# Weighted expert rows, accumulating gathers and a one-scan ranking in a two-layer attention and mixture-of-experts kernel

## Chip, cores and metric

The kernel runs on one NeuronCore of a Trainium2 chip. The metric is the device time of one launch in microseconds (us), taken as the median of several executions. Lower is better.

## What is computed

Two layers work on 16 sequences of 256 tokens with 128 features in float32. Each layer normalises x and adds an attention branch and a mixture-of-experts branch to it:

```python
x = L0_attn_x                                   # (16, 256, 128)
xn = layernorm(x)
x = x + L0_attention(xn)                        # 16 heads of 8, full softmax
      + L0_block(xn)                            # attention again (other weights), h = xn + att,
                                                # then h + moe(layernorm(h)): 8 experts, top 2, F = 512
xn = layernorm(x)
x = x + L1_attention(xn)                        # 16 heads of 64, causal; only the diagonal of the
                                                # softmax weighs the values ('bhmm,bhmv->bhmv')
      + L1_moe(xn)                              # 16 experts, top 2, F = 256, capacity 640 per expert
# moe, per token: sum over its two experts of weight * expert(token)
# weights L0: the two softmax shares, scaled to sum 1
# weights L1: sigmoid(logit) / (sum of the two + 1e-6); a token beyond an expert's capacity counts 0
```

## The kernel before

Every engine has one program written out by hand, and semaphores join them. The 4096 tokens are 32 tiles of 128. X holds the residual in SBUF (tile t is `X[:, t, :]`), XN and YN hold normalised rows, HB holds the inner residual of layer 0 and later other things.

The order of the work on TensorE (PE) is this.

- Set-up, then layer 0's attention as 32 jobs, one for each pair of a sequence and an attention: jobs 0 to 15 belong to the block's attention, 16 to 31 to the plain one. A job has eight units. In a unit PE computes scores of job n+2 (L1446), transposed scores of job n (L1466) and the values (L1481), VectorE (DVE) takes the maxima for job n+2 (L890), and ScalarE (ACT) computes the exponentials (L600). ACT copies the finished context of job n-1 (`ctxT`, L634) in the first unit of job n. GpSimd (POOL) splits the queries and keys of job n+3 into a high and a low part (`split`, L453 and L455), and SyncE (SP) sends them to the row tiles (`rows<-nat`, L275). PE needs the rows of job n+3 at the start of job n+1.
- Between jobs 16 and 17, `route(0)` computes the logits of layer 0's experts. In jobs 17 to 19 DVE runs `ranking(0)`: a chain of small operations, each waiting for the one before. It finds the top two experts of every token, ranks the tokens in each expert and writes the slots `slot_to` and `slot_from`. `next(chain)` runs a given number of its steps in each unit.
- POOL scatters the rows YN to the DRAM table xg0: 64 indirect DMAs (L433) in blocks between the splits of jobs 23 to 28.
- After job 25 come the 40 expert steps of layer 0 (`experts`), 256 slots each. SP loads slots and weights (L310 to L316) and stores results to yg0 (L323). DVE adds the second bias while it takes the result out of PSUM (L1013).
- Jobs 26 to 31 follow. POOL gathers the results with 64 indirect DMAs (L442) into 16 buffers in HB, and DVE multiplies each with its weight and adds it to X (`combine`, L1037). `added_by(v)` says how many are added by unit v, counted from job 26. When both of a tile's rows are in, DVE takes the tile's statistics (L801). The normalisation of layer 1 is taken in parts: tiles 0 to 15 and 16 to 23 by ACT (`norm_x`, L561) and 24 to 31 by DVE (L1327).
- Layer 1's attention is 64 cycles of four heads. In a cycle DVE does two maxima (L1244, L1249), eight products with the diagonal (L1258) and one weighting (L1276). Cycles 0 to 6 also carry the logits of layer 1's router (`ROUTE_AT`), and DVE runs `ranking(1)`, six steps a cycle, from cycle 8 (`RANK_FROM`). POOL scatters XN (L433 again).
- After cycle 35 come the 16 experts of layer 1 (L1851, L1864), then cycles 36 to 63. In them POOL gathers 64 times and DVE adds with `collect` (L1297), while `add_y` (L1286) adds the attention result of a tile to X. SP writes X out in five parts.

## Time and profile before

| | |
|---|---|
| median of 3 runs | 1315.04 us (1306.58 to 1315.99) |
| the profiled execution | 1310.91 us |
| its span, first to last instruction | 1308.7 us |
| mean granted TensorE clock | 0.903 of full |
| PE busy | 1193.2 us, 91% |
| DVE busy | 847.4 us, 65% |
| ACT busy | 786.0 us, 60% |
| POOL busy | 388.1 us, 30% |

The span is the part that the profile resolves. The profiled execution is 2.2 us longer than its span, and 4.1 us below the median. A share of busy time is an average over all stages, so it doesn't say what a stage waits for; that is read in stretches of the span. PE's matmuls are pipelined and their ends are modelled: a PE that is 100% busy at a low clock is not at its peak.

### The profile page before, as it was taken

Reading aid. Unit: us, or ns where it says so; the run is one execution under the profiler, and the core shown is the slowest. Engines: PE = TensorE matmul, PEld = TensorE weight load, DVE = VectorE, ACT = ScalarE, POOL = GpSimd, SP = SyncE. Lnnn points to the kernel's source line nnn. Section 1 sums busy time; section 2 is a strip of 40 time slices with the busy share of each in tenths; the row PEclk is TensorE's granted clock in tenths of the full one; section 3 lists DMA queues with packets and bytes.
Section 4 is the critical chain, followed back from the end, with each engine's and each line's share of the span. In section 5 each row is a group of like instructions: output and inputs, shape, how many; then the busy total and the mean of one; then the engine's idle time right before and its main releaser. Section 6 shows DMA issues by size and latency. Waiting matters only on the chain.

```text
span 1308.7 us, 27190 instructions
## 1 busy us (share of the span) xinstructions
PE 1193.2 (91%) x9525; PEld 862.2 (66%) x9525; DVE 847.4 (65%) x2313; ACT 786.0 (60%) x1883; POOL 388.1 (30%) x435
## 2 busy tenths in 40 slices
PE   3899999999999887999988987778999899999998
PEld 2455555556645546998954456656888677788886
DVE  6767777766688761222268536689878533589986
ACT  3667677666347653343355667546888622488885
POOL 6113222235016774000067500000773000354410
PEclk9579999979569988999987568888999899999999
DMA  5113332111014425776723100000112056211110
GB/s 144 70 65 145 134 115 83 51 50 50 26 42 145 128 71 170 200 203 202 195 78 93 43 9 2 1 1 1 52 53 64 19 168 168 81 40 46 46 32 17
DMA packets 129100, 107.99 MB, mean 83 GB/s; under 512 B 19248, under 2 KB 112992, under 8 KB 128992
## 3 DMA queue, kind: packets, MB, share of 16 engines
q1 hardware_dynamic: 116912, 79.02, 20.4%
q0 software_dynamic: 11072, 27.28, 6.4%
q8 instruction: 66, 1.08, 0.3%
q10 hardware_dynamic: 1008, 0.26, 0.1%
q14 instruction: 42, 0.34, 0.1%
HBM read 49.38 MB, written 31.46 MB: 62 GB/s over the span
## 4 chain that ended last, share of the span: by engine, by line
PE 61%; DVE 13%; SPq 7%; issue 7%; POOL 6%; ACT 4%; DMA 1%; DVEq 0%; ACTq 0%; POOLq 0%
PE ps L1481 8%; PE ps L1768 6%; PE ps L1466 6%; DVE negm L890 5%; PE ps L1795 4%; PE ps L1830 4%; PE ps L1446 4%; POOL xg L433 4%; PE ps L1864 3%; PE ps L1809 3%; PE ps L1425 3%; PE ps L1851 3%; PE ps L1780 3%; SPq L319 2%; PE ps L1816 2%
## 5 line engine op out<-in xcount | busy, mean ns | idle before, releaser
L890 DVE TENSOR_REDUCE negm<-ps 128x4 f32<-128x1024 f32 x256 | 311.3, 1221 | 118.7 <-PE ps L1446 116.5
L600 ACT ACTIVATE probs<-ps 128x1024 f32<-128x1024 f32 x256 | 260.7, 1024 | 141.8 <-PE ps L1466 140.9
L442 POOL DMA_INDIRECT HB<-yg,slot_from x128 | 123.5, 964 | 379.5 <-DMA yg<-ey 290.0
L1481 PE MATMUL ps<-probs,va 128*32 128x256 f32 x2048 | 190.5, 449 | 8.6 <-ACT ctxT L634 3.0
L1466 PEld LDWEIGHTS ps<-rows 32*128 32x128 f32 x1024 | 88.0, 212 | 131.8 <-issue 111.5
L741 ACT ACTIVATE EX<-ps,nm 128x256 f32<-128x256 f32 x256 | 117.8, 474 | 63.0 <-DVE nm L1249 63.0
L1466 PE MATMUL ps<-rows 32*128 32x256 f32 x1024 | 145.8, 367 | 3.8 <-DVE negm L890 3.4
L1446 PE MATMUL ps<-rows 31*128 31x256 f32 x1024 | 123.6, 323 | 15.2 <-DVE negm L890 6.7
L611 ACT ACTIVATE YN<-ps,b1T 128x256 f32<-128x256 f32 x160 | 62.7, 474 | 88.7 <-PE ps L1637 88.7
L433 POOL DMA_INDIRECT xg<-XN,slot_to x64 | 62.7, 980 | 178.3 <-DVE tmp L1208 159.1
L1258 DVE CUSTOM_DVE_ANT_0 DG<-EX,ident 128x128 f32<-128x128 f32 x512 | 115.3, 285 | 0.3
L1446 PEld LDWEIGHTS ps<-rows 31*128 31x128 f32 x1024 | 91.8, 216 | 28.2 <-DVE negm L890 8.8
L453 POOL CAST nat<-qk 128x512 fp32r<-128x512 f32 x32 | 19.6, 614 | 249.7 <-ACT qk L581 134.0
L734 ACT ACTIVATE EX<-ps,nm 128x128 f32<-128x128 f32 x256 | 90.7, 381 | 2.3 <-DVE nm L1244 2.2
L1481 PEld LDWEIGHTS ps<-probs,va 128*32 128x32 f32 x2048 | 43.6, 115 | 63.5 <-issue 41.8
L1249 DVE TENSOR_REDUCE nm<-ps 128x4 f32<-128x1024 f32 x64 | 78.3, 1223 | 8.6 <-PE ps L1798 6.4
L1648 PE MATMUL ps<-ew,YN 128*128 128x128 f32 x640 | 80.2, 279 | 2.3 <-DMA ew<-in_L_ffn_w_dram 2.1
L1637 PE MATMUL ps<-exT,ew 128*128 128x256 f32 x320 | 77.6, 386 | 1.5 <-DVE exT L1005 1.5
L1648 PEld LDWEIGHTS ps<-ew,YN 128*128 128x128 f32 x640 | 74.6, 192 | 6.2 <-issue 3.4
L1795 PE MATMUL ps<-U 64*128 64x256 f32 x512 | 74.4, 410 | 0.0
L1244 DVE TENSOR_REDUCE nm<-ps 128x4 f32<-128x512 f32 x64 | 44.1, 690 | 46.3 <-PE ps L1782 44.2
L717 ACT ACTIVATE U<-ps 128x1024 f32<-128x1024 f32 x64 | 65.3, 1020 | 10.2 <-PE ps L1768 10.2
(259 smaller groups left out, 2335.3 us busy)
## 6 DMA issues: line engine op xcount, KB each, us to landing
rows<-nat SPq DMA_DIRECT2D x96, 256.0 KB, 3.0
ew<-in_L_ffn_w_dram SPq DMA_DIRECT2D x80, 256.0 KB, 2.9
xg<-zeros POOLq DMA_DIRECT2D x20, 512.0 KB, 3.3
ex<-xg SPq DMA_DIRECT2D x40, 128.0 KB, 2.3
yg<-ey SPq DMA_DIRECT2D x40, 128.0 KB, 2.1
ex<-xg SPq DMA_DIRECT2D x16, 320.0 KB, 3.4
yg<-ey SPq DMA_DIRECT2D x16, 320.0 KB, 2.8
ew<-in_L_ffn_w_dram SPq DMA_DIRECT2D x32, 128.0 KB, 2.9
```

The costliest lines, as they stand in the source:

```text
L433: pool.indirect_dma_start(out=xg[l], out_offset=bass.IndirectOffsetOnAxis(ap=slot_to[:, k, t:t + 1].bitcast(U32), axis=0), in_=rows_of[:, ...
L442: pool.indirect_dma_start(out=got[n % 16], out_offset=None, in_=yg[l], in_offset=bass.IndirectOffsetOnAxis(ap=slot_from[:, k, t:t + 1].bit ...
L600: act.activation(probs[:, u % 2, :, :], turned_at(n, u).rearrange("p b (g q) -> p (b g) q", g=2), ACT.Exp, scale=SCALE).then_inc(s["exp_do ...
L734: last = act.activation(EX0[gp][:, i, :], early_at(i), ACT.Exp, bias=nm[gp][:, 0, i:i + 1], accum_out=den[p][:, 0, 4 * g + i:4 * g + i + 1])
L741: last = act.activation(EX1[gp][:, i, :], late_at(i), ACT.Exp, bias=nm[gp][:, 1, i:i + 1], accum_out=den[p][:, 1, 4 * g + i:4 * g + i + 1])
L890: dve.tensor_reduce(negm[n % 2][:, sq, :].rearrange("p (d r) -> p d r", d=2)[:, :, at:at + 2], plain_at(n, u).rearrange("p b (g k) -> p b ...
L1258: last = dve.tensor_tensor_reduce(out=DG[gp][:, half, i, :], in0=src, in1=ident[:, :], scale=1.0, scalar=0.0, op0=ALU.mult, op1=ALU.add, a ...
L1446: last = pe.matmul(dst[:, di, dg * S:(dg + 1) * S], rows[j][r, 2 * c + dg, 0, sq * P:(sq + 1) * P], rows[j][r, 2 * c + dg, 1, :], start=Tr ...
L1466: last = pe.matmul(dst[:, di, dg * S:(dg + 1) * S], rows[j][r, 2 * c + dg, 1, kt * P:(kt + 1) * P], rows[j][r, 2 * c + dg, 0, :], start=Tr ...
L1481: last = pe.matmul(pv_at[32 * x:32 * x + 32, c * S:(c + 1) * S], va[j][:, kt].rearrange("p a b e -> p (a b e)")[:, at:at + 32], probs[:, u ...
L1648: last = pe.matmul(ps[:, 6 + p, k * D:(k + 1) * D], ex[p]["g"][:, f, k * P:(k + 1) * P], ex[p]["w2"][:, f, :], start=(f == 0), stop=(f == ...
L1795: pe.matmul(late_at(2 * c + r), u[h, c, P:2 * P], u[h, 2 + c, :], start=(c == 0), stop=False)
```

## The change

- The expert tables get wider rows: 136 floats instead of 128 (`DW`). Column 128 of XN and YN (now in `XW` and `YW`) holds the token's weight for the expert that the row goes to. The 32 scatters of the first choice go first; then POOL waits until they have landed, copies the second weights into the column (`second_weights`), and scatters the second choice.
- The expert stages multiply their result with the weight column. In layer 0 DVE copies two weights for each step into `wfirst` or `wnext`, adds the bias as before, waits, multiplies, and moves the next weights. In layer 1 the copy out of PSUM becomes a multiplication.
- The gathers go straight into X as accumulating DMAs (`compute_op=ALU.add`). `combine` and `collect` are gone. A tile's second gather waits for its first and is issued two tiles later (`LAG`); a first gather waits until attention has been added to the tile (`x_added`, or `y_added` for the first 19 tiles of layer 1). From tile 19 on, `add_y` waits for the tile's gathers.
- The ranking's tables are laid out expert by expert, with the 32 tiles innermost. One `tensor_tensor_scan` along all tiles and experts replaces a prefix sum in five doublings, and another one the prefix over experts. The sigmoid is taken as its negative reciprocal, so one full reciprocal over 512 elements goes; reciprocals of the tops replace it. The slot arithmetic is shortened. Reductions over experts now read with a step of 32 elements.
- The ranking runs 2 steps a unit in jobs 17 and 18 (before 2 in job 17 and 4 after it), and 4 steps a cycle from cycle 9 (before 6 from cycle 8).
- Layer 1's normalisation has the parts 0 to 11 and 12 to 19 (ACT) and 20 to 31 (DVE, four tiles in each of cycles 4, 5 and 6). The router's groups 5, 6 and 7 move one cycle later.
- The scatter blocks of layer 0 are 10, 11, 11, 10, 11, 11 instead of 6, 10, 10, 10, 10, 18.
- The tables are cleared in 20 pieces of 1088 columns, and a row of zeros for dropped tokens is added.

```diff
+    DW = D + 8
-    RANK_FROM = 8
-    ROUTE_AT = {0: (0,), 1: (1,), 2: (2,), 3: (3, 4), 4: (5,), 5: (6,), 6: (7,)}
+    RANK_FROM = 9
+    ROUTE_AT = {0: (0,), 1: (1,), 2: (2,), 3: (3, 4), 5: (5,), 6: (6,), 7: (7,)}
+    SUMMED_FIRST = 19
+    LAG = 2
...
-            return min(max(122 * (v - 3) // 100, 0), TOP * NT)
-
-        A_END, B_END = NT // 2, NT - 8
+            return min(max(3 * (v - 9) // 5, 0), NT)
+
+        A_END, B_END = 12, 20
...
-            sp.wait_ge(s["weights_ready"], 1)
+            sp.wait_ge(s["map_ready"], 1)
...
-                    sp.wait_ge(s["e_turned"], STEPS0 + e + 1)
+                    sp.wait_ge(s["e_copied"], STEPS0 + e + 1)
                     load_tokens(e + 2, p)
...
+            def second_weights(l):
+
+                pool.wait_ge(s["scattered"], 16 * NT * (TOP * l + 1))
+                pool.tensor_copy((YW, XW)[l][:, :, D], tw[:, 1, :]).then_inc(s["second_weights"], 1)
+                pool.wait_ge(s["second_weights"], l + 1)
+
+            def gather(l, k, t):
+
+                if k:
+                    pool.wait_ge(gathered[0][t % 8], 16 * (NT // 8 * l + t // 8 + 1))
+                elif l == 0:
+                    pool.wait_ge(s["x_added"], t // QT + 1)
+                elif t < SUMMED_FIRST:
+                    pool.wait_ge(s["y_added"], t + 1)
+                if t >= 8:
+                    pool.wait_ge(gathered[k][t % 8], 16 * (NT // 8 * l + t // 8))
                 pool.indirect_dma_start(
-                    out=got[n % 16], out_offset=None, in_=yg[l],
-                    in_offset=bass.IndirectOffsetOnAxis(ap=slot_from[:, k, t:t + 1].bitcast(U32), axis=0)).then_inc(gathered[n % 16], 16)
+                    out=X[:, t, :], out_offset=None, in_=yg[l],
+                    in_offset=bass.IndirectOffsetOnAxis(ap=slot_from[:, k, t:t + 1].bitcast(U32), axis=0),
+                    compute_op=ALU.add).then_inc(gathered[k][t % 8], 16)
+
+            in_turn = [(k, t - LAG * k) for t in range(NT + LAG) for k in range(TOP) if 0 <= t - LAG * k < NT]
...
-            ends = (0, 6, 16, 26, 36, 46, TOP * NT)
+            ends = (0, 10, 21, 32, 42, 53, TOP * NT)
...
-                    if pas and n < n0 + 5:
-                        job(n, chain, 2 if n == n0 + 1 else 4)
+                    if pas and n < n0 + 3:
+                        job(n, chain, 2)
...
+                    kept = dve.tensor_copy((wfirst if isinstance(i, int) and i < 2 else wnext)[p][:, 0:2], ex[p]["x"][:, 0:2, D])
...
+                    dve.tensor_tensor(y, y, wfirst[p][:, 0:2].unsqueeze(2).broadcast_to([P, 2, D]), ALU.mult).then_inc(s["e_added"], 1)
+                    if more:
+                        dve.wait_ge(s["e_copied"], i + 3)
+                        dve.wait_ge(s["e_added"], i + 1)
+                        dve.tensor_copy(wfirst[p][:, 0:2], wnext[p][:, 0:2]).then_inc(s["e_weight"], 1)
...
-                dve.scalar_tensor_tensor(out=X[:, t, :], in0=got[m % 16], scalar=tw[:, k, t:t + 1], in1=X[:, t, :],
-                                         op0=ALU.mult, op1=ALU.add).then_inc(s["combined"], 1)
...
+            def stats_x(t):
+
+                dve.wait_ge(gathered[1][t % 8], 16 * (t // 8 + 1))
+                take_stats(X, t)
...
-                    then(dve.tensor_scalar(tb, ta, 1.0, None, ALU.add))
-                    yield
-                    then(dve.reciprocal(lg, tb))
-                    yield
...
+                    then(dve.tensor_scalar(lg, ta, -1.0, 1.0, ALU.mult, ALU.subtract))
+                    yield
+                for k, chosen in enumerate((first_oh, second_oh)):
+
+                    then(dve.tensor_reduce(top[:, k, :], by_token(lg), AX.X, ALU.max))
...
+                then(dve.tensor_copy(flat(tot), at[1]))
+
+                then(dve.tensor_tensor_scan(out=upto[:, 1:E * NT + 1], data0=flat(tot), data1=at[1], initial=0.0, op0=ALU.add, op1=ALU.max))
+                dve.tensor_tensor(flat(rk), at[0], upto[:, 1:E * NT + 1], ALU.add).then_inc(s["sums_kept"], 1)
...
-                while k < NT:
-                    dve.tensor_copy(b[:, 0:k, :], a[:, 0:k, :]).then_inc(s["dve_step"], 1)
-                    steps[0] += 1
-                    then(dve.tensor_tensor(b[:, k:NT, :], a[:, k:NT, :], a[:, 0:NT - k, :], ALU.add))
...
-                if collected[0] > TOP * t:
-                    dve.wait_ge(s["combined"], TOP * NT + collected[0])
+                if t >= SUMMED_FIRST:
+                    dve.wait_ge(gathered[1][t % 8], 16 * (NT // 8 + t // 8 + 1))
                 dve.tensor_tensor(X[:, t, :], ps[:, bank, 0:D], X[:, t, :], ALU.add).then_inc(s["y_added"], 1)
...
-                if n == 4:
-                    normalise_rest()
+                if n in (4, 5, 6):
+                    normalise_group(n + 1)
```

## Rows read from the trace of the kernel before

**Rows 1.** Page, part 4: shares of the span in the chain that ended last.
```profile
PE 61%; DVE 13%; SPq 7%; issue 7%; POOL 6%; ACT 4%; DMA 1%; DVEq 0%; ACTq 0%; POOLq 0%
```

**Rows 2.** Windows: us, then busy PE, PEld, DVE, ACT, POOL, clock, DMA share, GB/s.
```profile
363.70:399.80 36.10, 33.15 (x290) 18.11 (x290) 33.19 (x73) 19.82 (x24) 9.72 (x10) 0.77 0.27 83
399.80:427.20 27.40, 27.06 (x290) 15.44 (x292) 22.11 (x27) 19.87 (x25) 18.55 (x19) 1.00 0.46 133
680.30:697.30 17.00, 14.96 (x146) 8.10 (x146) 16.49 (x30) 9.94 (x13) 13.42 (x15) 0.90 0.32 94
697.30:715.50 18.20, 16.33 (x144) 9.03 (x144) 14.73 (x28) 9.91 (x12) 12.81 (x15) 0.78 0.28 86
715.50:736.90 21.40, 19.13 (x134) 9.80 (x134) 17.35 (x42) 11.76 (x14) 13.81 (x15) 0.50 0.17 46
736.90:751.90 15.00, 14.32 (x98) 5.97 (x98) 4.63 (x15) 12.91 (x22) 8.39 (x10) 0.50 0.17 41
775.60:841.10 65.50, 54.80 (x384) 44.97 (x383) 40.82 (x179) 44.77 (x157) 0.00 (x0) 0.87 0.00 1
841.10:928.80 87.70, 69.90 (x483) 55.18 (x481) 76.57 (x270) 48.13 (x179) 10.42 (x11) 0.90 0.03 9
928.80:1028.10 99.30, 99.30 (x810) 83.70 (x809) 78.07 (x348) 82.81 (x310) 52.30 (x54) 1.00 0.15 49
1136.30:1276.40 140.10, 140.10 (x1141) 118.09 (x1140) 126.22 (x549) 115.52 (x432) 57.91 (x60) 1.00 0.16 41
```

**Rows 3.** The same windows for L1244 alone, which runs once a cycle.
```profile
841.10:928.80 87.70, 6.84 (x10) 0.90 0.03 9
928.80:1028.10 99.30, 11.76 (x17) 1.00 0.15 49
```

**Rows 4.** Chain that ended last, 426 to 500 us: start, length, work.
```profile
451.25 5.06 DMA rows<-nat
...
495.32 2.05 DMA ex<-xg
```

**Rows 5.** What PE waited for, 427 to 500 us: total, times, longest.
```profile
PE ps L1628 <- DMA ex<-xg: 9.8, 1, 9.8
```

**Rows 6.** Timeline of POOL: a split, then scatters; start, length, [idle before].
```profile
447.93 0.62 POOL L453 CAST nat<-qk 128x512 fp32r<-128x512 f32 x1
...
450.07 1.00 POOL L433 DMA_INDIRECT xg<-YN,slot_to  x1 [0.16 <-issue]
451.38 0.96 POOL L433 DMA_INDIRECT xg<-YN,slot_to  x1 [0.30 <-issue]
```

**Rows 7.** Line L433, POOL's scatters: ns min/median/max, first and last start.
```profile
L433 POOL DMA_INDIRECT xg<-YN,slot_to x64: 957/967/1170, 391.8 to 489.0; - x64
L433 POOL DMA_INDIRECT xg<-XN,slot_to x64: 965/969/1066, 915.3 to 996.3; - x64
```

**Rows 8.** Groups of DVE: count, busy us, mean ns, idle before.
```profile
L1037 DVE SCALAR_TENSOR_TENSOR X<-HB,tw,X 128x128 f32<-128x128 f32 x64 | 23.2, 362 | 2.0
L1297 DVE SCALAR_TENSOR_TENSOR X<-HB,tw,X 128x128 f32<-128x128 f32 x64 | 20.6, 346 | 2.4
L1089 DVE RECIPROCAL LG<-TB 128x512 f32<-128x512 f32 x1 | 3.4, 3353 | 0.0
L1093 DVE TENSOR_REDUCE top<-LG 128x32 f32<-128x512 f32 x2 | 1.4, 686 | 0.1
L1369 DVE COPY tmp<-LG 128x32 f32<-128x32 f32 x1 | 0.2, 189 | 0.0
```

**Rows 9.** Timeline of POOL, 660 to 667 us: one gather.
```profile
664.09 0.94 POOL L442 DMA_INDIRECT HB<-yg,slot_from  x1 [0.30 <-issue]
```

**Rows 10.** DMA issues by line: the gathers, median us to landing.
```profile
HB<-yg,slot_from POOLq DMA_INDIRECT x128, 2.5
```

**Rows 11.** Timeline in one expert step of layer 0, DVE and SP.
```profile
562.64 0.42 DVE L1013 TENSOR_TENSOR ey<-ps,HB 128x256 f32<-128x256 f32 x1 [1.64 <-PE ps L1648]
...
564.00 0.40 SPq L323 DMA_DIRECT2D yg<-ey  x1
```

More of the change, by code:

```diff
@@ L132, in build @@
         tj = sb("tj", [P, TOP, NT])
+        wfirst = [sb(f"wfirst{p}", [P, CT]) for p in range(2)]
+        wnext = [sb(f"wnext{p}", [P, CT]) for p in range(2)]
         tw = sb("tw", [P, TOP, NT])
@@ L348, in _ @@
             load_up(e, 0)
-            sp.wait_ge(s["e_turned"], 2)
+            sp.wait_ge(s["e_copied"], 2)
             load_x(3, 1)
@@ L395, in _ @@
             for first_tile, end in zip([0] + ends, ends):
-                sp.wait_ge(s["combined"], TOP * NT + TOP * end)
+                for t in range(max(first_tile, end - 8), end):
+                    sp.wait_ge(gathered[1][t % 8], 16 * (NT // 8 + t // 8 + 1))
                 sp.wait_ge(s["y_added"], end)
@@ L516, in _ @@
             left = READY + 4
-            for m in range(TOP * NT):
-                gather(0, m)
+            for m, (k, t) in enumerate(in_turn):
+                gather(0, k, t)
                 if left < JOBS and m == 6 + 11 * (left - READY - 4):
@@ L525, in _ @@
             pool.wait_ge(s["slots_ready"], 2)
-            for m in range(TOP * NT):
-                scatter(1, XN, m)
+            for k in range(TOP):
+                if k:
+                    second_weights(1)
+                for t in range(NT):
+                    scatter(1, k, t)
             for p in range(2):
                 pool.wait_ge(e_stored[p], 16 * (STEPS0 // 2 + E1 // 2))
-            for m in range(TOP * NT):
-                gather(1, m)
+            for k, t in in_turn:
+                gather(1, k, t)
         @block.scalar
@@ L964, in job @@
                         if v >= 0:
-                            for m in range(added_by(v - 1), added_by(v)):
-                                combine(m)
+                            for t in range(tiles_by(v - 1), tiles_by(v)):
+                                stats_x(t)
                         if v == ROOT_AT:
@@ L1157, in ranking @@
-                    for e in range(E):
-                        if e == 0:
-                            then(dve.tensor_scalar(emapf[:, :], stepf[:, :], cnt[:, x, 0:1], None, ALU.is_ge))
-                            yield
-                        else:
-                            then(dve.scalar_tensor_tensor(out=emapf[:, :], in0=stepf[:, :], scalar=cnt[:, x, e:e + 1], in1=emapf[:, :],
-                                                          op0=ALU.is_ge, op1=ALU.add))
-                            yield
@@ new lines, in ranking @@
+                    yield
+                    then(dve.scalar_tensor_tensor(out=rk, in0=rk, scalar=float(CAP), in1=ta, op0=ALU.is_lt, op1=ALU.mult))
+                    yield
+                for k, chosen in enumerate((first_oh, second_oh)):
+                    then(dve.tensor_tensor(ta, chosen, rk, ALU.mult))
+                    yield
+                    then(dve.tensor_reduce(slot[:, k, :], by_token(ta), AX.X, ALU.add))
+                    yield
+                then(dve.tensor_copy(slot_from[:, :, :], slot[:, :, :]))
@@ new lines, in ranking @@
+                if l == 0:
+                    dve.tensor_copy(slot_to[:, :, :], slot[:, :, :]).then_inc(s["slots_ready"], 1)
+                else:
+                    spare = tmp[:, 0:2, :].rearrange("p k t -> p t k")
+                    then(dve.scalar_tensor_tensor(out=spare, in0=slot[:, :, :].rearrange("p k t -> p t k"), scalar=0.0, in1=dump[:, :, :],
+                                                  op0=ALU.is_equal, op1=ALU.mult))
+                    yield
+                    dve.tensor_tensor(slot_to[:, :, :], slot[:, :, :], tmp[:, 0:2, :], ALU.add).then_inc(s["slots_ready"], 1)
@@ L1337, in cycle @@
                 max0(n)
-                for _ in range(3):
+                for _ in range(2):
                     next(chain, None)
@@ L1350, in cycle @@
                 max1(n)
-                for _ in range(3):
+                for _ in range(2):
                     next(chain, None)
@@ L1361, in cycle @@
                 if n < 4:
-                    done = added_by(UNITS * HELD - 1)
-                    for m in range(done + 3 * n, TOP * NT if n == 3 else done + 3 * n + 3):
-                        combine(m)
+                    done = tiles_by(UNITS * HELD - 1)
+                    for t in range(done + 3 * n, min(done + 3 * n + 3, NT) if n < 3 else NT):
+                        stats_x(t)
                 if n == 3:
@@ L1387, in _ @@
                 weigh(LAST - 3 + i, END_AT[i], bank)
-            for m in range(fetched(LAST - CUT - 2), TOP * NT):
-                collect(m)
             add_y(B - 2, 1)
```

338 lines of the change are left out of this document (139 added, 199 removed).

## The prediction, made before the changed kernel was built or run

> **What bounds the kernel now.** I read the chain that ended last, then windows cut where a job or cycle begins, then the waits and timelines of the stages that stand out. The chain is 61% PE, 13% DVE and 6% POOL [rows 1]. So PE bounds most of it, and DVE and POOL bound certain stages. The windows say which [rows 2].
> - Jobs 20 and 21, with no extra work on DVE, take 13.7 us each; DVE is busy for 11.1 us of that. Jobs 18 and 19 carry `ranking(0)` and take 36.1 us for the two, 8.7 us more. Jobs 27, 28 and 29 carry `combine` and take 17.0, 18.2 and 21.4 us. In job 27 DVE is busy for 16.5 of 17.0 us, so it bounds. In job 29 the clock is 0.50 (1.2 GHz) and PE is busy for 19.1 of 21.4 us.
> - Cycles 18 to 34 take 5.84 us each, with PE busy all the time and DVE for 4.59 us. Cycles 8 to 17 carry `ranking(1)` and take 8.77 us, with DVE busy for 7.66 us [rows 2, 3]. So ten cycles cost 29.3 us more than plain ones, and DVE bounds them.
> - From 1136 to 1276 us PE is busy all the time although DVE runs `collect`. DVE has room there.
> - From 391.8 to 489.0 us POOL issues 64 scatters between splits [rows 7]. The rows of job 26 land at 456.3 us, the first expert load is issued at 495.3 us [rows 4], and PE waits 9.8 us for it [rows 5]. POOL sets this end.
>
> **The change, part by part.**
>
> *Ranking of layer 1.* DVE's own part of it before: 76.57 us less 10 times 4.59, 30.7 us [rows 2, 3]. After, I count 21 operations over 512 elements at 0.69 us (14.5 us), two that multiply and add constants at some 0.45, nine over 32 or 64 elements at 0.19 to 0.5 (2.3 us), and the scan. What goes is the reciprocal of 3.35 us [rows 8], the five doublings with their copies, two validity products with their sums, and two operations of masking. The scan isn't in the trace. Its bounds are one pass of 0.69 us and the slowest row of that size, 3.35 us [rows 8]; I take 0.7, since it too is one pass over 512 elements. The sum is 18.4 us, 12.3 less. In the cycles before, 30.7 us of ranking cost 29.3, or 0.95 for each us, so this gives back 11.7 us; I take 11, as PE waits for the matrix sums as before and the add after the scan is one operation later. Bounds are 8 and 13.
>
> The Trainium skill (DVE: opcode table, instruction layouts, handler registers and perf-mode slots, "Datapath and trigger behaviour") says that the built-in scan runs at half throughput. By that the scan would take an estimated 1.2 us and the sum would lose 0.5 us; no row here shows it.
>
> *When the slots come.* The chain starts a cycle later and has 30 steps to the slots at 4 a cycle, so they are ready in cycle 16 instead of 15. Scatters took 915.3 to 996.3 us and layer 1's experts began after 1028 us [rows 2, 7]. In the new kernel 19 cycles of 5.84 us (111 us) follow the slots, and POOL needs 64 times 1.27 us [rows 6] and one landing of about 2.5 us [rows 10] before the second weights: 84 us. Cost nothing; the cover is 25 us.
>
> *Ranking of layer 0.* Steps 17 on, in jobs 18 and 19, were ten operations over some 256 elements (about 0.42 us, between 0.19 for 32 and 0.69 for 512 [rows 8]) and about 35 small ones, some 11 us. After, the rest in job 18 is seven wide and eleven small ones, 5.2 us. Of the 8.7 us excess some 3.8 stay, so 5 us less by job 20, about 2.7 of it before the split at which the scatters can begin. The matrix sums now make DVE wait one unit earlier, with one set of maxima behind them; I charge 1 us, bounds 0 and 3.
>
> *Scatters of layer 0.* 64 at 1.27 us are 81.3 us, and a split between them adds 2.14 us less the usual gap, some 2.1 [rows 6], five times. Before, the 97.2 us from first to last start held 6.5 us of waiting for keys [rows 7]. With blocks of 10 or 11 this goes, as POOL is now always behind. `second_weights` sits behind split 25, whose 2.1 us cover most of a landing; I charge 1 us for it, bounds 0 and 3.5 (a landing and a copy). What is queued behind it are ten scatters and split 26. From about 390 us the last scatter ends near 483, 7 us earlier. But splits 25 to 27 come 2 to 3 us later than before, and rows wait for them [rows 4], so PE's job 25 ends no earlier than now. PE's 9.8 us wait [rows 5] shrinks by 6 us: the layer 0 experts begin 6 us sooner. Bounds 1 and 10. Rows of 544 bytes instead of 512 cost in the issue nothing that a row shows; the scatter and gather differ by only 0.03 us [rows 7, 9].
>
> *Expert steps of layer 0.* The second multiplication costs 0.42 us like the bias add [rows 11] and a hand-over, 0.55 together. The add ends at 563.06 and SP issues the store at 564.00, since it reads the expert number first; so 0.9 us cover it and 0.4 remain. Without that cover each of 40 steps would lose up to 0.5 us. I charge 1 us for the stage and its wider loads, bounds 0 and 5.
>
> *Expert stage of layer 1.* A copy becomes a product of the same size, and the token load waits for `e_copied`, about 1 us later, two experts ahead of its use. Nothing.
>
> *Jobs 26 to 31.* `combine` leaves DVE: 64 at 0.362 us [rows 8], about ten a job. Job 27 then has 11.1 us plus five statistics, 12.5 us, less than the 13.7 in which plain jobs run; I take 14.3 us. Jobs 27 to 29 go from 56.6 to 42.9 us, 13.7 less. That supposes that PE gets its full clock, as in jobs 20 and 21 (1.00). If it stays at 0.50, PE's own 16.3 and 19.1 us [rows 2] are the floor, and the gain is 7. Job 30 takes 15.0 us at 0.50 with PE busy for 14.3; at full clock ACT's 12.9 would be next. I take 1.3 us for jobs 30 and 31, so 15 in all, bounds 7 and 22. Next late after DVE is POOL: its split for job 31 ends near the time at which job 29 wants the rows, if a gather keeps its price.
>
> *The accumulating gather.* No row shows one. A plain gather is issued in 0.94 us with a gap of 0.30 [rows 9] and lands after 2.5 [rows 10]. Nothing makes one that also reads its destination cheaper. The lower bound is 0.94; the upper is twice that, a read and a write of the tile. I take 0.94, since a scatter, which goes the other way, costs 0.97 [rows 7], so the price hangs on 128 row addresses. Between a tile's two gathers stand four others, 6.2 us: a landing of up to 5 us is hidden. `x_added` comes every job for two tiles and holds back only tiles 24 on, whose statistics come 1 to 3 cycles after the jobs.
>
> *Cycles 0 to 7.* Eleven combines leave (4 us of DVE) and four statistics and four normalisations come. DVE is busy for 41 of 65.5 us [rows 2], so little is on the path. The router's group in cycle 4 moves to cycle 7, alike. I take 1 us less, bounds 4 less and 4 more.
>
> *Cycles 36 to 63.* `collect` goes (20.6 us [rows 8]), but PE fills these cycles: nothing. `add_y` of tile 19 now waits: tile 18 is added two cycles earlier (11.7 us), and 7 gathers at 1.25 and a landing of 2.5 us follow, 11.3 us. Cost 0 to 1.
>
> *Early part.* One more clearing DMA and two small memsets of POOL lie beside DVE-paced jobs: nothing.
>
> **Sum.** Minus 6, minus 15, minus 11, minus 1, plus 1, plus 1: 31 us less than the profiled execution's 1310.9 us, 1280 us. That execution is 4.1 us below the median of the runs shown, so I name 1284 us.
>
> **Rivals.**
> - *A. The accumulating gather is dear (slower).* Its place is POOL after each expert stage. In layer 0 split 31 stands behind 29 gathers and has no slack, in layer 1 the 42nd gather must land 60 us after the first for `add_y` of tile 19. So each us on a gather costs about 29 plus 42 us. It eats the whole gain when the period passes 1.75 us (an issue of 1.4). At twice the issue, 0.94 more, the loss is some 64 us: 1348 us. For it: a read and an add are new, and POOL's queue is in line with `split`. Against: gather and scatter cost alike.
> - *B. The clock stays low in jobs 27 to 31.* DVE's time goes but PE needs it at 1.2 GHz, as it did in job 29 with PE 89% busy. Gain 7 instead of 15: 1292 us.
> - *C. Wide steps are slow on DVE.* Six reductions in each ranking now read with a step of 128 bytes. In the trace a copy of 32 elements with a step of 64 bytes takes 0.189 us [rows 8], like contiguous ones of that size, which speaks against it. If the reductions' 0.69 us doubled, layer 1 would lose 4 us and layer 0 about 1.5: 1290 us. The Trainium skill (SBUF — State Buffer, "Door 1: The DMA port swizzle") says that each access that crosses to a new 16-byte line pays a penalty. By that rule this rival would come true; the copy with a step, the only such row, shows no penalty.
> - *D. The clock is full in jobs 30 and 31 too, and POOL's end gives its 10 us.* 7 and 4 us more than the sum: 1273 us.
> - *E. Something else takes the freed time* (rows that come late after `split`, PE's waits for sums) and nothing is seen: 1312 us.
>
> **How the numbers follow.** Forecast 0.52, A 0.10, B 0.15, C 0.09, D 0.08, E 0.06. The range reaches from D's upper part, 1264, to 1304, which holds B, C and the unfavourable bounds of the other parts; A and most of E are left out. About 1% (13 us) is what a measurement of this kernel can tell from no change. Faster by more: forecast, B, C and D less their bad tails, 0.82. Same: most of E, some of B and of a mild A, 0.09. Slower: A, 0.09.
>
> **What would show it.** Cycles 8 to 17 near 7.6 us with DVE busy near 6.4; jobs 27 to 29 near 14.3 us at a clock of 0.9 or more; PE's wait for the first `ex` near 3 us; the scan near 0.7 us; gathers at 0.94 us; POOL without waits on `gathered`. The prediction is wrong if a gather's issue is above 1.3 us, if POOL waits for landings, or if the clock in jobs 27 to 30 is 0.5.

## The result and the profile after: slower, by the price of the accumulating gather

The changed kernel takes 1328.1 us, the median of 4 runs (1327.5 to 1330.3), against 1315.5 us of the kernel before in the same set; the ratio is 1.011 with a 95% interval of 1.005 to 1.016. Ratios, here and below, leave out the executions that took over 1.5% more than the fastest of the same kernel. Forecast were 1284 us and a range to 1304. Rival A came true. Its places and its rate were on record: an issue of 1.55 us instead of 0.94 is 0.61 more, times 71 is 43, and 1284 + 43 is 1327 us. That the total fits so closely is luck, as its terms were off both ways; they are taken one by one below.

The page, part 4, answers to [rows 1]. The profiled execution's span is 1325.6 us. POOL's share of the chain went from 6% to 10%.
```profile
PE 59%; DVE 10%; POOL 10%; SPq 7%; issue 7%; ACT 5%; DMA 2%; DVEq 0%; POOLq 0%; ACTq 0%
```
The gathers (L453) by line: nanoseconds min/median/max with the first and last start, who waited for them, and their landing. They answer to [rows 9, 10], where the issue was 0.94 us and the landing 2.5.
```profile
L453 POOL DMA_INDIRECT X<-yg,slot_from x128: 1532/1550/1682, 658.0 to 1244.6; - x128
...
who waited for it (us, times):
  DVE X L1270: 19.9, 1
...
DMA to landing us min/median/max: 3.2/3.3/5.2
```
The windows of the changed kernel, with the columns of [rows 2]: jobs 18 and 19, jobs 27 to 30, cycles 0 to 7 and 8 to 17, and cycles 46 and 47.
```profile
363.10:399.40 36.30, 33.37 (x290) 18.48 (x292) 27.23 (x44) 19.82 (x25) 10.28 (x11) 0.77 0.28 86
...
681.10:702.60 21.50, 17.09 (x146) 9.38 (x148) 12.50 (x17) 9.88 (x13) 18.21 (x14) 0.74 0.37 69
702.60:724.70 22.10, 22.10 (x144) 12.01 (x146) 12.23 (x18) 9.93 (x13) 18.92 (x13) 0.50 0.38 70
724.70:744.50 19.80, 18.48 (x132) 9.34 (x134) 12.04 (x25) 11.63 (x14) 16.66 (x11) 0.50 0.31 39
744.50:759.60 15.10, 15.01 (x102) 6.36 (x104) 1.99 (x7) 11.47 (x17) 12.66 (x9) 0.50 0.31 37
784.10:846.30 62.20, 50.58 (x384) 40.95 (x383) 38.80 (x177) 44.39 (x156) 5.45 (x4) 0.95 0.04 6
846.30:925.00 78.70, 67.36 (x481) 54.60 (x480) 67.17 (x242) 48.73 (x180) 8.29 (x9) 0.91 0.03 8
...
1185.60:1217.40 31.80, 13.17 (x96) 10.97 (x95) 8.59 (x40) 9.75 (x38) 26.61 (x18) 0.73 0.35 52
```
Read beside [rows 2], stage by stage:
- Cycles 8 to 17 give back 9.0 us (87.7 to 78.7), and VectorE does 9.4 us less there. This part worked.
- Jobs 18 and 19 give nothing back (36.1 to 36.3), although VectorE does 6.0 us less.
- Jobs 27 to 29 take 63.4 us instead of 56.6; forecast were 42.9. VectorE is busy 12.0 to 12.5 us in each, as forecast. In job 27 POOL is busy for 18.2 of 21.5 us, and in jobs 28 and 29 the clock is 0.50.
- Cycles 46 and 47 take 31.8 us where their neighbours take 5.8 each. Cycles 18 to 34 are unchanged (99.3 and 99.6).

The chain that ended last shows both places. First the stretch before the rows of job 30 land, which PE needs to begin job 28 (start, length, work): a gather on POOL, then the split that stands behind 18 of them, the issue on SP, and the transfer for which PE waits. PE begins a job some 3 us before the window of that job, so this wait stands in the window of job 27.
```profile
691.42 1.55 POOL X L453
692.98 0.62 POOL nat L467
693.68 1.29 POOL nat L469
694.98 0.60 SPq L276
...
696.29 3.30 DMA rows<-nat
```
And the end of the stall in cycle 46, in layer 1: 79.7 us after the first gather of this layer (1127.2) the one for tile 19 lands, and only then come the tile's sum (L1270), the normalised scores in the same queue (L1262) and PE.
```profile
1201.69 1.54 POOL X L453
...
1203.54 3.25 DMA X<-yg,slot_from
1206.88 0.29 DVE X L1270
...
1209.15 0.61 DVE O L1262
```

### The profile page after: what moved, and what is told of

Read it like the earlier page. It is cut to its first block, busy times and chain, and to the rows that moved or that the text cites. A ratio compares the mean times of both kernels' runs of the same rounds, so it can differ in the third digit from the quotient of the medians.

```text
span 1325.6 us, 27253 instructions
## 1 busy us (share of the span) xinstructions
PE 1201.0 (91%) x9525; PEld 866.5 (65%) x9525; DVE 825.9 (62%) x2264; ACT 785.8 (59%) x1879; POOL 464.8 (35%) x440
## 4 chain that ended last, share of the span: by engine, by line
PE 59%; DVE 10%; POOL 10%; SPq 7%; issue 7%; ACT 5%; DMA 2%; DVEq 0%; POOLq 0%; ACTq 0%
PE ps L1454 8%; PE ps L1741 6%; PE ps L1439 6%; PE ps L1768 4%; POOL xg L433 4%; PE ps L1803 4%; PE ps L1419 4%; POOL X L453 4%; DVE negm L911 3%; PE ps L1837 3%; PE ps L1782 3%; PE ps L1824 3%; PE ps L1398 3%; PE ps L1753 2%; SPq L320 2%
## 5 line engine op out<-in xcount | busy, mean ns | idle before, releaser
L453 POOL DMA_INDIRECT X<-yg,slot_from x128 | 199.3, 1557 | 335.4 <-issue 166.5
L1454 PE MATMUL ps<-probs,va 128*32 128x256 f32 x2048 | 194.6, 457 | 6.1 <-ACT probs L624 3.4
L1439 PE MATMUL ps<-rows 32*128 32x256 f32 x1024 | 148.8, 373 | 1.5 <-DVE negm L911 1.3
L1244 DVE CUSTOM_DVE_ANT_0 DG<-EX,ident 128x128 f32<-128x128 f32 x512 | 115.7, 288 | 0.2
L635 ACT ACTIVATE YW<-ps,b1T 128x256 f32<-128x256 f32 x160 | 62.8, 475 | 88.8 <-PE ps L1610 88.7
L433 POOL DMA_INDIRECT xg<-XW,slot_to x64 | 62.3, 974 | 143.0 <-DVE slot_to L1209 123.8
L1235 DVE TENSOR_REDUCE nm<-ps 128x4 f32<-128x1024 f32 x64 | 78.3, 1224 | 10.2 <-PE ps L1771 8.3
L1621 PE MATMUL ps<-ew,YW 128*128 128x128 f32 x640 | 79.9, 278 | 2.7 <-DMA ew<-in_L_ffn_w_dram 2.2
L1621 PEld LDWEIGHTS ps<-ew,YW 128*128 128x128 f32 x640 | 74.6, 192 | 6.9 <-issue 5.3
L1803 PE MATMUL ps<-PoT,O1T 128*128 128x128 f32 x512 | 69.8, 282 | 0.3 <-ACT O1T L771 0.2
```

Source lines behind the costliest of these rows:

```text
L433: pool.indirect_dma_start(out=xg[l], out_offset=bass.IndirectOffsetOnAxis(ap=slot_to[:, k, t:t + 1].bitcast(U32), axis=0), in_=(YW, XW)[l] ...
L453: pool.indirect_dma_start(out=X[:, t, :], out_offset=None, in_=yg[l], in_offset=bass.IndirectOffsetOnAxis(ap=slot_from[:, k, t:t + 1].bitc ...
L1244: last = dve.tensor_tensor_reduce(out=DG[gp][:, half, i, :], in0=src, in1=ident[:, :], scale=1.0, scalar=0.0, op0=ALU.mult, op1=ALU.add, a ...
L1439: last = pe.matmul(dst[:, di, dg * S:(dg + 1) * S], rows[j][r, 2 * c + dg, 1, kt * P:(kt + 1) * P], rows[j][r, 2 * c + dg, 0, :], start=Tr ...
L1454: last = pe.matmul(pv_at[32 * x:32 * x + 32, c * S:(c + 1) * S], va[j][:, kt].rearrange("p a b e -> p (a b e)")[:, at:at + 32], probs[:, u ...
L1621: last = pe.matmul(ps[:, 6 + p, k * D:(k + 1) * D], ex[p]["g"][:, f, k * P:(k + 1) * P], ex[p]["w2"][:, f, :], start=(f == 0), stop=(f == ...
```

## Experiments

Theory A: the addition makes the gather dear for GpSimd, and this costs time at two places only, in the splits behind it in jobs 27 to 29 and in tile 19's sum in cycle 46; the rest of the forecast holds. Rivals: the destination or the order of the gathers makes them dear; or the dearer gathers cost everywhere; or something else ate the gain.

A kernel's time on these chips spreads by over 1%, and the granted clock goes with it: the stretches at clock 0.50 are not equally long in every execution of the same kernel. Within one kernel the time falls by 9 to 10 us for each 0.01 of mean granted clock (the kernel before: 25 runs from 0.875 to 0.918). So each kernel is judged by its ratio to the kernel before in the same set, and single profiles only stage by stage, clock beside clock.

### 1. The same gathers without the addition

```diff
-    in_offset=bass.IndirectOffsetOnAxis(ap=slot_from[:, k, t:t + 1].bitcast(U32), axis=0),
-    compute_op=ALU.add).then_inc(gathered[k][t % 8], 16)
+    in_offset=bass.IndirectOffsetOnAxis(ap=slot_from[:, k, t:t + 1].bitcast(U32), axis=0)).then_inc(gathered[k][t % 8], 16)
```


> The changed kernel with its 128 gathers written as plain indirect DMAs: same order, same waits, same destinations in X, only without the addition. It leaves out the two expert rows' addition to the residual (each gather overwrites the row that it should add to), and moves the same rows. Theory A (the adding itself is what makes a gather dear): GpSimd's time on a gather falls from 1.56 us to about 0.96, the period from 1.86 to 1.25, the landing from 3.3 to 2.5, the wait of 20 us in the last tiles goes, and the time is near 1285 us. Rival (the destination in X, or the order with the second choice four tiles behind, makes it dear): 1.5 us and 1.8 us stay, and the time is 1328. A third case: the price of the gathers goes but the time stays above 1300, and then something other than the gathers ate the forecast gain.

Measured: 1283.1 us, ratio 0.977 (0.965 to 0.988). The gathers by line:
```profile
L453 POOL DMA_INDIRECT X<-yg,slot_from x128: 940/945/1095, 665.4 to 1204.8; - x128
...
DMA to landing us min/median/max: 2.4/2.5/4.0
```
Issue and landing are those of the kernel before, with the destination still in X and in the same order, so the rival falls: the addition alone is dear. A second trace of it is in the queue's row (packets, MB, share). The first is of the changed kernel:
```profile
q0 software_dynamic: 25440, 28.46, 9.4%
```
The second is of this experiment, with as many bytes:
```profile
q0 software_dynamic: 11104, 28.46, 6.7%
```
That is 14336 packets more for 128 gathers, 112 each. Jobs 27 to 29 and 30 in this experiment:
```profile
689.70:706.00 16.30, 16.27 (x148) 9.13 (x150) 11.69 (x17) 9.99 (x13) 8.43 (x9) 0.81 0.25 78
706.00:720.30 14.30, 13.24 (x146) 7.44 (x144) 11.77 (x18) 9.91 (x13) 11.32 (x13) 1.00 0.35 103
720.30:735.10 14.80, 11.45 (x132) 5.98 (x130) 12.34 (x27) 11.53 (x14) 11.14 (x13) 0.95 0.21 53
735.10:750.20 15.10, 15.01 (x102) 6.36 (x104) 1.99 (x7) 11.47 (x17) 7.11 (x8) 0.50 0.15 40
```
The 14.3 us of the forecast stand in job 28, at clock 1.00, and the three jobs take 45.4 us (forecast 42.9). With the price of a gather taken out, the total of the other terms fits: 0.977 times 1315.5 is 1285 us, 1270 to 1300 by the interval. That doesn't make each of them right; some missed, as shown below.

### 2. Layer 1's gathers in another order

```diff
-    SUMMED_FIRST = 19
+    SUMMED_FIRST = 20
...
+        turns = list(range(14)) + list(range(20, NT)) + list(range(14, 20))
...
-            for k, t in in_turn:
+            for k, t in late_turn:
                 gather(1, k, t)
```
Here late_turn is in_turn with the tiles in the order of turns. Waits on a tile's gathers count their places in that order.

> The changed kernel with layer 1's gathers in another order: tiles 0 to 13, then 20 to 31, and tiles 14 to 19 last, so that no token tile's own sum has to wait for a gather; as many gathers, each as dear as in the changed kernel. Theory A: in the changed kernel the addition of tile 19 waited 19.9 us for an accumulating gather of the same tile, and this wait has the whole path behind it; without it the last cycles take 6 us each again, and the time falls by 15 to 20 us to about 1310. Rival: the queue of gathers itself ends last, so the end of the kernel waits for the same gathers later; then the time stays within 4 us of 1328.

Measured: 1316.5 us, ratio 0.997 (0.989 to 1.005). Cycles 46 and 47, which took 31.8 us:
```profile
1197.90:1209.50 11.60, 11.60 (x97) 9.78 (x95) 8.61 (x39) 9.91 (x38) 9.77 (x7) 1.00 0.30 37
```
20.2 us are back, PE is busy all the time, and nothing later is longer. The rival falls: the last gather starts at 1256.9 us, 61 us before the end, so the queue had room and only the order was wrong. An issue stayed at 1.55 us. The median fell by 12 us, where Theory A had 15 to 20; it is compared across two sets, and in this profile jobs 18 and 19 took 44.8 us at a clock of 0.50 instead of 36.3.

### 3. The last splits earlier

```diff
-                if left < JOBS and m == 6 + 11 * (left - READY - 4):
+                if left < JOBS and m == 5 + 7 * (left - READY - 4):
```


> The changed kernel with the three splits of q, k and v rows that GpSimd makes between layer 0's gathers put after gathers 5, 12 and 19 instead of 6, 17 and 28. Theory A: with a gather period of 1.86 us, 11 gathers between two splits are 20 us, more than a job of attention takes (15 us), so jobs 29 to 31 wait for their rows; with 7 gathers between them the splits come 13 us apart, and jobs 27 to 31 lose 8 to 12 us in all, the time is about 1317. Rival: layer 0's gathers themselves are what jobs 26 to 31 wait for (normalised rows come out of them), and earlier splits push these back; then the time is within 3 us of 1328 or above.

Measured: 1320.1 us, ratio 1.007 (1.002 to 1.013), against 1.011 and 1.023 (below) of the changed kernel. Jobs 27 to 29:
```profile
698.60:714.70 16.10, 16.09 (x146) 8.95 (x148) 11.53 (x17) 9.89 (x13) 10.26 (x8) 0.81 0.33 73
714.70:728.90 14.20, 13.25 (x144) 7.45 (x146) 11.77 (x19) 9.92 (x13) 12.13 (x10) 1.00 0.43 88
728.90:743.90 15.00, 11.58 (x132) 6.12 (x134) 12.43 (x26) 11.64 (x14) 12.63 (x8) 0.94 0.30 37
```
They take 45.3 us instead of 63.4, as in experiment 1, with all gathers still accumulating. By the medians, which are of two sets, the gain is 8 us, as Theory A has it, and not the 18 of these windows. In this profile jobs 18 and 19 ran at clock 0.50 throughout and took 45.1 us instead of 36.3, and they began 6.3 us later (369.4 against 363.1), which hides 15 of the 18. Experiment 5 has a pair without this difference.

### 4. The changed kernel once more, as a measure

No edit.

> The changed kernel once more, unchanged, as the common measure for this set, since one kernel's times on these chips spread by over 1%. Every theory: the time again at 1318 to 1330 us with one wait of about 20 us in cycle 46 and a gather period of 1.86 us in every profile, whatever the granted clock does. If the wait of cycle 46 or the period differs, they belong to one execution and not to the kernel.

Measured: 1339.8 us (1323.4 to 1341.7), ratio 1.023 (1.012 to 1.034). The median is 10 us above the span that was expected. The marks hold: a period of 1.86 us and a wait of 19.8 us in cycle 46. Its windows are jobs 18 and 19, then 27 to 29:
```profile
360.80:405.90 45.10, 45.10 (x290) 24.77 (x292) 27.06 (x42) 19.88 (x25) 13.56 (x14) 0.50 0.24 75
...
694.20:716.80 22.60, 22.60 (x146) 12.38 (x148) 12.12 (x17) 9.85 (x13) 19.32 (x14) 0.50 0.37 68
716.80:738.30 21.50, 16.85 (x144) 9.19 (x146) 12.87 (x18) 9.98 (x13) 18.54 (x13) 0.74 0.39 72
738.30:757.80 19.50, 18.52 (x132) 9.38 (x134) 12.04 (x25) 11.66 (x14) 16.15 (x12) 0.50 0.30 37
```
The same kernel took 36.3 us for jobs 18 and 19 in the first profile and 45.1 here, with the same work and clocks of 0.77 and 0.50.

### 5. Both repairs

The edits of 2 and 3 together.

> The changed kernel with both repairs: layer 1's gathers in the order 0 to 13, 20 to 31, 14 to 19, and the splits of the last jobs after gathers 5, 12 and 19. All gathers still add, at 1.56 us each. Theory A (the cost lies in two places, the late splits of jobs 29 to 31 and the wait of tile 19's sum, and nowhere else): both gains add up, the first set's -12 and -8 us, so the time is 1300 to 1310, about that of the kernel before or just under, and cycle 46 takes 6 us. Rival (accumulating gathers also burden the rest, by their twofold traffic or by GpSimd's time): no more is gained than by the better repair alone, 1315.

Measured: 1295.9 us, ratio 0.988 (0.982 to 0.994), 4 us below what was expected. Against the changed kernel in the same set, that is 1.023 to 0.988, 3.4%. The same windows, and cycles 46 and 47:
```profile
360.80:405.90 45.10, 45.10 (x290) 24.77 (x290) 27.16 (x42) 19.86 (x25) 13.56 (x14) 0.50 0.24 75
...
692.90:709.20 16.30, 16.28 (x146) 9.13 (x146) 11.45 (x16) 9.92 (x12) 12.59 (x10) 0.80 0.37 77
709.20:723.10 13.90, 13.25 (x144) 7.45 (x144) 11.79 (x19) 9.93 (x12) 12.07 (x9) 1.00 0.43 89
723.10:738.00 14.90, 11.47 (x132) 6.00 (x132) 12.49 (x26) 11.54 (x13) 12.48 (x8) 0.97 0.30 37
...
1197.90:1209.50 11.60, 11.60 (x96) 9.78 (x95) 9.60 (x43) 9.45 (x37) 9.70 (x7) 1.00 0.29 35
```
This pair is the cleanest comparison, as both executions had the same clock up to job 25. The spans are 1338.0 and 1301.6 us, 36.4 apart. Of these, 63.6 less 45.1 is 18.5 us in jobs 27 to 29, and 31.8 less 11.6 is 20.2 us in cycles 46 and 47. The two make 38.7; 2.6 are lost again in cycles 8 to 17 (76.1 and 78.7 us, at clocks of 0.96 and 0.91). These are the two places of rival A; what PE does between job 25 and job 27 gives 1.2 us more, and nothing else gives anything. The medians lie 43.9 us apart, more than this pair shows. The rival falls: the gathers' higher price is still paid 128 times (1.55 us, a landing of 3.3), and from the start of job 27 to the end this kernel takes the same time as experiment 1 with its plain gathers, 608.7 us and 608.5 (1301.6 less 692.9 and 1298.2 less 689.7).

### 6. Between the two kernels: plain gathers, VectorE adds

```diff
-                    out=X[:, t, :], out_offset=None, in_=yg[l],
+                    out=got[n % 16], out_offset=None, in_=yg[l],
...
+                    dve.tensor_tensor(X[:, t, :], got[m % 16], X[:, t, :], ALU.add).then_inc(s["combined"], 1)
...
-                if left < JOBS and m == 6 + 11 * (left - READY - 4):
+                if left < JOBS and m == 6 + 8 * (left - READY - 4):
```


> A version between the two kernels: the changed kernel's weighted expert rows, its ranking and its normalisation in 3 parts, but plain gathers into 16 buffers of their own, and VectorE adds each to the residual (64 additions of 128x128 in each layer, about 0.2 us each as the trace of the kernel before has them); the splits of the last jobs after gathers 6, 14 and 22. Theory A: the gathers are cheap again (0.96 us) and the VectorE work that the accumulating DMAs saved, some 13 us in each layer, is spread beside other engines' work, so the time is 1290 to 1302, under the kernel before and under the changed one. Rival: VectorE bounds the stages in which these additions stand, and the time is 1312 or above.

Measured: 1301.5 us, ratio 0.989 (0.983 to 0.995), as Theory A has it. What GpSimd waited for in layer 0's gathers (total, times, longest), and the additions:
```profile
POOL HB L448 <- DVE X L1061: 35.6, 18, 17.0
```
```profile
L1061 DVE TENSOR_TENSOR X<-HB,X 128x128 f32<-128x128 f32 x64 | 18.5, 288 | 3.8 <-DVE X L1061 0.5
```
An addition took 0.288 us and not 0.2, so the VectorE time that the accumulating DMAs save is 18.5 us in layer 0 and 16.7 in layer 1, not 13. A buffer comes free only when VectorE has added it, and this spread the gathers over 121 us.

### 7. The same with earlier splits

```diff
-                if left < JOBS and m == 6 + 8 * (left - READY - 4):
+                if left < JOBS and m == 4 + 7 * (left - READY - 4):
```


> The version with plain gathers and VectorE additions again, now with the splits of the last jobs after gathers 4, 11 and 18 instead of 6, 14 and 22. In the first of these versions jobs 27 to 29 still took 16.5, 17.9 and 19.6 us where 14.3 to 14.9 are shown at full clock. Theory A (the splits are late by some microseconds and the fallen clock follows from that idle time): jobs 27 to 29 gain 4 to 9 us and the time is 1290 to 1298. Rival (VectorE's 64 additions in these jobs are what fills them): no gain, 1298 to 1304.

Measured: 1294.3 us, ratio 0.988 (0.976 to 0.999). The median lies in Theory A's span, but the ratio is that of experiment 6 and jobs 28 and 29 are no shorter (17.9 and 19.6 us there):
```profile
691.30:713.30 22.00, 22.00 (x144) 11.91 (x146) 14.85 (x28) 9.84 (x13) 12.59 (x14) 0.50 0.22 67
713.30:732.80 19.50, 18.52 (x132) 9.37 (x134) 15.65 (x38) 11.66 (x14) 11.11 (x12) 0.50 0.15 42
```
PE is busy 22.00 of 22.00 us in job 28, so no wait for rows is left, and yet the clock is 0.50. That idle time at the splits pulls the clock down, as I had put it, isn't borne out by this profile, and neither is the rival, as VectorE has 7 us to spare in job 28. On the time this run is inconclusive.

### 8. VectorE's work given back in jobs 18 and 19

```diff
+                        if pas and n in (18, 19):
+                            dve.wait_ge(s["ident_ready"], 1)
+                            i = 2 * (UNITS * (n - 18) + u)
+                            dve.tensor_reduce(filler[:, i:i + 2], ident[:, None, :].broadcast_to((P, 2, P)), AX.X, ALU.max)
```


> The changed kernel with 16 more VectorE reductions of 256 elements (about 0.42 us each, 6.7 us in all, results unused), one in each unit of jobs 18 and 19. In the changed kernel VectorE does 27.2 us of work there in 36.3 us, in the kernel before 33.2 us in 36.1. Theory A (TensorE at its low clock is what fills these two jobs): they stay at 36 us, or at 45 us if the clock is low through both, as they are without the filler. Rival (the forecast's step: VectorE's work is on the path there): they get 4 to 6 us longer than in profiles of the changed kernel with the same granted clock.

Measured: 1337.2 us, one run. Jobs 18 and 19:
```profile
361.60:406.70 45.10, 45.10 (x290) 24.75 (x292) 32.45 (x58) 19.88 (x25) 13.57 (x14) 0.50 0.23 75
```
VectorE does 5.4 us more than in experiment 4 and the two jobs take the same 45.1 us at the same clock of 0.50, with PE busy for all of them. So at this clock VectorE isn't what fills them. At 0.77 the pair to read is [rows 2] with the profile after: 33.19 and 27.23 us of VectorE, 36.1 and 36.3 us. Both pairs say the same. This run has no second execution.

### 9. The kernel before with earlier splits

```diff
-                if left < JOBS and m == 6 + 11 * (left - READY - 4):
+                if left < JOBS and m == 5 + 8 * (left - READY - 4):
```


> The kernel before, with one edit: the splits of jobs 29 to 31 after gathers 5, 13 and 21 instead of 6, 17 and 28. Theory A (the forecast's 15 us in jobs 26 to 31 need VectorE's relief or the granted clock, not only early splits): within 6 us of the kernel before, above 1300, with jobs 27 and 28 still at 17 to 18 us. Rival (the splits' places alone held these jobs back, in the kernel before too): jobs 27 to 29 fall to 15 us each and the kernel to 1295 to 1300, so the repaired versions owe part of their lead to this and not to the change.

Measured: 1310.6 us, ratio 1.000 (0.996 to 1.003). So earlier splits alone give nothing in the kernel before, where VectorE still weighs and adds in these jobs. Theory A had jobs 27 and 28 at 17 to 18 us; in this profile jobs 27 to 29 took 18.2, 22.0 and 21.3 us at clocks of 0.78, 0.50 and 0.50, and PE waited for no rows in them.

### 10. Both repairs with still earlier splits

```diff
-                if left < JOBS and m == 5 + 7 * (left - READY - 4):
+                if left < JOBS and m == 4 + 6 * (left - READY - 4):
```


> The changed kernel with both repairs, and the splits of the last jobs still earlier: after gathers 4, 10 and 16 instead of 5, 12 and 19. Theory A (with 5, 12 and 19 no job waits for its rows any more, so nothing is left to gain there): the same as the version with 5, 12 and 19, 1290 to 1300, and jobs 27 to 29 at 14 to 15 us at a full clock. Rival (the gathers of layer 0 that are pushed back now end last): first cycles of layer 1's middle longer, 1300 or above.

Measured: 1296.6 us, ratio 0.979 (0.973 to 0.985), the lowest of those that compute all. This ratio rests on three of the six executions; the median of all six is 1.1% under that of the kernel before (1311.5). The intervals of 5 and 10 touch, and the medians are 1295.9 and 1296.6, so I call them alike. Jobs 27 to 29 in its profile, which was one at a low mean clock (0.895):
```profile
691.90:714.40 22.50, 22.50 (x146) 12.33 (x147) 12.12 (x17) 9.89 (x13) 11.42 (x8) 0.50 0.27 56
714.40:730.70 16.30, 16.01 (x146) 9.05 (x148) 11.75 (x18) 9.98 (x13) 9.03 (x7) 0.80 0.28 66
730.70:747.40 16.70, 12.09 (x132) 6.29 (x130) 11.67 (x24) 11.59 (x14) 13.96 (x10) 0.82 0.30 37
```
The three take 55.5 us and not the 45 of experiment 5, with job 27 at a clock of 0.50 and no wait of PE for rows, so Theory A missed here. Jobs 30 and 31 take 43.2 us against 39.2 in experiment 5. With the splits this early GpSimd stands before two of them and waits for the queries and keys of ScalarE, with the remaining gathers behind it (total, times, longest):
```profile
POOL nat L473 <- ACT qk L608: 16.0, 2, 9.4
```
VectorE's statistics wait 23.9 us for gathers in jobs 30 and 31, against 16.1 in experiment 5. This is the rival's mechanism, in these two jobs and not in the cycles after them; whether it costs the kernel time is not shown, as the medians of 5 and 10 are equal.

## Why the prediction was wrong

**The step that failed** is the one under "The accumulating gather": "Nothing makes one that also reads its destination cheaper. The lower bound is 0.94; the upper is twice that, a read and a write of the tile. I take 0.94". The bounds held, the choice didn't. The issue is 1.55 us, 1.65 times the plain one, the period 1.86 us and the landing 3.3 us. The reason for the low end was the scatter's 0.97 us [rows 7], "so the price hangs on 128 row addresses". A scatter only writes, and no DMA in the trace read its destination, so it said nothing about such a transfer. Rival A had the mechanism, both places and a break-even below the measured period. It had a chance of 0.10 because the choice between the two ends, 0.94 and 1.88, went by the nearest row alone, and the range left it out although 71 us hung on each us of the price. Two of the forecast's signs of being wrong came, an issue above 1.3 us and a clock of 0.5; the third, POOL waiting for landings, did not.

**Rival A's own terms.** The 42 for each us in layer 1 give 25.6 us; cycle 46 and 47 lost 20.2 (experiments 2, 5). The 29 in layer 0 give 17.7 us; jobs 27 to 29 lost 18.5 (experiments 4, 5). For the latter the picture was only half right: of the 63.4 us in the profile after, PE waited for rows for 4.4 us in jobs 27 to 29, once, and that was behind the 18th gather and not the 29th; most of the loss is PE's own work at a clock of 0.50. Two of the rival's sums were off: 31 us over 71 is 0.44, a break-even at an issue of 1.38 and a period of 1.68 us, not 1.75, and 0.94 times 71 is 67 us, not 64.

**Jobs 26 to 31, minus 15.** VectorE's relief came as worked out (12.5 us in job 27). Once the rows come in time, jobs 27 to 29 take 45.1 to 45.4 us, 11.2 to 11.5 less than before; forecast were 13.7. That was so in three versions in which PE waits under 1 us for rows in these jobs and VectorE doesn't add (experiments 1, 3, 5). It was not so in a fourth, experiment 10, with 55.5 us in its one profile. In job 30 the clock stayed at 0.50 there and it took 15.1 us, so the 1.3 us for jobs 30 and 31 did not come. Rival B, the low clock, did come in the changed kernel, as a companion of A.

**Ranking of layer 0, 5 us less by job 20.** Missed. I put the 8.7 us by which jobs 18 and 19 exceed plain jobs down to VectorE's work, as it was busy for 33.2 of 36.1 us. The clock of 0.77 stood in the same row [rows 2], against 1.00 in jobs 20 and 21, and PE was busy for 33.15 us. Experiment 8 shows, in one execution, that VectorE's 5 us are free there. The sum didn't need these 5 us by themselves: its minus 6 is for PE's wait for the first expert rows.

**Scatters and the start of the experts.** PE's wait for the first expert rows went from 9.8 us to 0.8, where I had said about 3. Behind it PE waits 3.6 us for VectorE's copies (0.7 at its first copy before). What PE waited for from 427 to 500 us, total, times, longest, to be read against [rows 5]:
```profile
PE ps L1610 <- DVE exT L1030: 3.6, 2, 2.8
PE ps L1419 <- DMA rows<-nat: 2.5, 1, 2.5
PE ps L1601 <- DMA ex<-xg: 0.8, 1, 0.8
```
But job 25 ended 2.7 us later (490.5 instead of 487.8), and the row for rows<-nat, 2.5 us, shows keys that came late behind a split. PE's first matmul on expert rows starts at 491.2 us instead of 497.5, so the minus 6 held at that point, though by a wait that shrank more and a job that ended later. The first gather began 3.5 us sooner (658.0 against 661.5), within the bounds of 1 and 10. From the first load of expert rows to the first gather it was 169.2 us (488.8 to 658.0) instead of 166.2 (495.3 to 661.5), 3 us more, where I had 1 and bounds of 0 to 5.

**Ranking of layer 1, minus 11.** 9.0 us came at a clock of 0.91 against 0.90. In experiment 4 the same ten cycles took 76.1 us at 0.96, and the kernel before's took 86.3 at 0.94 in experiment 9, 10.2 more. Both are within the bounds of 8 and 13. VectorE's own part is 67.17 less 45.9, 21.3 us, against 18.4 forecast. The rows of L1148 (the scan), L1122, L1128 and L1198 (the strided reductions) say where 2.6 of these 2.9 us are:
```profile
L1122 DVE TENSOR_REDUCE top<-LG 128x32 f32<-128x512 f32 x2 | 2.1, 1070 | 0.0
L1198 DVE TENSOR_REDUCE slot<-TA 128x32 f32<-128x512 f32 x2 | 2.1, 1036 | 0.1
L1128 DVE TENSOR_REDUCE tj<-TA 128x32 f32<-128x512 f32 x2 | 2.0, 1021 | 0.0
L1148 DVE TENSOR_TENSOR_SCAN upto<-total,ps 128x512 f32<-128x512 f32 x1 | 1.2, 1221 | 0.0
```
- The scan took 1.22 us, not the 0.7 that I took. The Trainium skill (DVE: opcode table, instruction layouts, handler registers and perf-mode slots, "Datapath and trigger behaviour") says that the built-in scan runs at half throughput; the trace agrees, with 1.221 us for 512 elements and 0.687 for 256. So 256 elements more cost the scan 0.53 us and the addition behind it 0.27 (0.425 and 0.692).
- The six reductions with a step of 128 bytes took 1.02 to 1.07 us instead of 0.686 [rows 8], 2.1 us together. Those of layer 0, over 256 elements, took 0.60 to 0.61 us, where the same reductions of the kernel before took 0.41 to 0.42. Rival C is true by half: a factor of 1.5, not 2. The Trainium skill (SBUF — State Buffer, "Door 1: The DMA port swizzle") names a penalty for each access that crosses to a new 16-byte line; a dearer strided read is what the rows show, and that this rule is its cause was not tried. My counter-evidence, a copy of 32 elements at 0.189 us, is too short to show a cost by the element: 0.35 us more on 512 elements makes, as an estimate, 0.02 us on 32.

**Cycles 36 to 63.** "Cost 0 to 1" for tile 19 became 20, by the gather's price alone: with plain gathers (experiment 1) these cycles take 5.8 us each. **Cycles 0 to 7** took 62.2 us at a clock of 0.95 and 64.4 at 0.87 in experiment 4, against 65.5 at 0.87: 1.1 less at equal clock, forecast 1.

**What stays open.** What decides the clock in jobs 27 to 29. It was at 0.50 to 0.75 in all four profiles with the late splits and accumulating gathers, at 0.80 and above in experiments 1, 3 and 5, and at 0.50 again in jobs of experiments 7 and 10 although PE waited for no rows there. So that early splits save 18 us in these jobs is seen in two profiles (experiments 3 and 5), and how they do it is open. And contiguous reductions in the expert-major tables were not tried.

## What to carry to other kernels

When a step has no row in the trace, don't take the bound that its nearest relative suggests without asking what the relative lacks: here, the read of the destination. Work out the slack of each place that hangs on it first; the two places with none (the splits behind the gathers, a tile's sum behind 42 of them) could be seen ahead, and moving them turned 1.1 to 2.3% slower into 1.2% faster (experiment 5). An accumulating DMA trades VectorE's time for the issuing engine's: 0.61 us on GpSimd against 0.29 on VectorE for the addition of a tile of 128x128 here, or 0.36 for a weighted one. In this kernel that paid only once nothing stood waiting behind the issuer's queue; the version that leaves the additions to VectorE came out alike (experiment 6, 0.989). And before an engine's busy share is taken as the bound of a stage, look at the clock in the same row.

## What the runs showed of the hardware

- An accumulating indirect gather of 128 rows of 512 bytes is issued in 1.55 us against 0.945, lands after 3.3 us against 2.5, and makes 112 packets more, with the same bytes in the queue's count.
- The same kernel ran the same two jobs in 36.3 and in 45.1 us, at clocks of 0.77 and 0.50. The time of a run goes with its mean granted clock, 9 to 10 us for 0.01 within one kernel.
- A reduction of 512 fp32 elements with a step of 128 bytes took 1.02 to 1.07 us against 0.686 for contiguous ones, and one of 256 elements 0.60 against 0.42. A scan (`tensor_tensor_scan`) took 1.22 us for 512 elements and 0.69 for 256.
